# Third-layer masks on GpSimd, two loads of x ahead of a bias and an adjacency, more idle products and new instruction orders in a graph-attention kernel

**Trace summary.** One profiled execution on the slowest core, in us unless ns is written; L12 is line 12 of the kernel. 1 busy time (PEld: TensorE's weight loads), 2 busy tenths in 40 slices (PEclk: granted clock), 3 DMA queues, 4 the chain that ended last, 5 costly groups with the idle time before them and its releaser, 6 DMA issues.

```text
span 101.5 us, 2534 instructions; the slowest of 8 cores (100.1 to 101.5 us)
## 1 busy us (share of the span) xinstructions
PE 93.4 (92%) x701; PEld 79.3 (78%) x701; DVE 84.6 (83%) x345; ACT 79.7 (79%) x230; POOL 56.7 (56%) x94
## 2 busy tenths in 40 slices
PE   5999999999999999999999999999999999947840
PEld 1345877888899898999979899999999898734520
DVE  4408799979998799987599889889979999999870
ACT  5035009799999999988999959999859895989980
POOL 6230535686717968497956199980259075422600
PEclk9999999999999999999999999999999999999999
DMA  1988997994000000000000000000000001101042
GB/s 55 207 219 239 321 314 139 277 317 143 4 3 6 0 0 3 3 6 0 0 0 0 0 6 0 0 3 3 6 0 0 0 0 52 55 0 58 0 155 103
DMA packets 6493, 6.85 MB, mean 67 GB/s; under 512 B 592, under 2 KB 5840, under 8 KB 6480
## 3 DMA queue, kind: packets, MB, share of 16 engines
q1 hardware_dynamic: 6480, 6.69, 22.9%
HBM read 5.64 MB, written 1.05 MB: 66 GB/s over the span
## 4 chain that ended last, share of the span: by engine, by line
PE 63%; DVE 11%; DMA 8%; issue 7%; SPq 3%; ACT 3%; POOL 1%; DVEq 0%; ACTq 0%; POOLq 0%
PE bank L1022 15%; PE bank L1100 14%; PE bank L1000 12%; DMA x_in<-in_x 8%; PE bank L1028 8%; PE bank L1037 6%; PE bank L1080 2%; PE bank L1015 2%; PE bank L1143 1%; DVE p_d L901 1%; SPq L355 1%; PE bank L963 1%; DVE top_d L894 1%; DVE rest_d L888 1%; PE bank L988 1%
## 5 line engine op out<-in xcount | busy, mean ns | idle before, releaser
L452 POOL TENSOR_SCALAR s_b<-s_b,inv_b 128x256 f32<-128x256 f32 x32 | 16.0, 515 | 7.3 <-DVE inv_b L806 7.0
L1100 PE MATMUL bank<-pT_b,xl 128*128 128x128 f32 x128 | 16.4, 275 | 0.0
L546 ACT ACTIVATE s_b<-s_b,min_b 128x256 f32<-128x256 f32 x32 | 16.0, 513 | 0.1
L1100 PEld LDWEIGHTS bank<-pT_b,xl 128*128 128x128 f32 x128 | 15.4, 192 | 0.0
L440 POOL TENSOR_TENSOR h1T_lo<-h1T,h1T_hi 128x512 fp32r<-128x512 f32 x8 | 10.4, 1310 | 7.9 <-DVE h1T L817 7.8
L702 DVE CUSTOM_DVE_ANT_0 s_b<-bank,maskT 128x256 f32<-128x256 f32 x32 | 11.8, 419 | 0.7 <-ACT bank L558 0.5
L934 PE MATMUL bank<-zeros 128*128 128x512 bf16 x25 | 8.9, 508 | 1.2 <-DVE zeros L652 1.2
L521 ACT ACTIVATE pT_b<-bank 128x512 f32<-128x512 f32 x16 | 9.7, 612 | 0.4 <-PE bank L1000 0.4
L1000 PE MATMUL bank<-ident,s_b 128*128 128x128 f32 x64 | 10.0, 278 | 0.0
L1022 PE MATMUL bank<-w_hi,hT_hi_a 128*128 128x256 f32 (+1 forms) x32 | 9.4, 317 | 0.0
L558 ACT ACTIVATE bank<-bank 128x512 f32<-128x512 f32 x16 | 8.6, 591 | 0.1
(11 more groups left out here) (139 smaller groups left out, 284.7 us busy)
## 6 DMA issues: line engine op xcount, KB each, us to landing
x_in<-in_x SPq DMA_DIRECT2D x4, 256.0 KB, 7.7
adjT<-in_adj_turned SPq DMA_DIRECT2D x4, 256.0 KB, 9.7
adj_d<-in_adj SPq DMA_DIRECT2D x4, 256.0 KB, 9.5
out_x<-u_d SPq DMA_DIRECT2D x8, 128.0 KB, 2.0
s_b<-in_w SPq DMA_DIRECT2D x2, 256.0 KB, 5.4
u_b<-in_w_turned SPq DMA_DIRECT2D x1, 512.0 KB, 9.2
h1T<-in_w SPq DMA_DIRECT2D x1, 512.0 KB, 11.7
b_row<-in_b SPq DMA_DIRECT2D x1, 256.0 KB, 7.4
```

The costliest lines, as they stand in the source:

```text
L452: last = nc.gpsimd.tensor_scalar(s[:, n, h, :], s[:, n, h, :], inv_b[b % 2][:, n, h:h + 1], 1.0, ALU.mult, ALU.mult)
L546: last = nc.scalar.activation(dst[:, i, :], src[:, i, :], ACT.Exp, bias=bias[:, i:i + 1], scale=-1.0, accum_out=sums[:, i:i + 1])
L1100: last = nc.tensor.matmul(to, xl[b % 2][:, k, h * F:(h + 1) * F], pT_b[b % 2][:, n, h, k, :], start=(k == 0), stop=(k == KC - 1))
```

**Timings so far.**

| | before |
|---|---|
| two timed runs, us | 103.38 and 106.91, median 105.14 |
| profiled execution, its own time / its span, us | 103.32 / 101.5 |
| spans of the eight cores, us | 100.1 to 101.5 |
| granted TensorE clock, cores | 0.991 to 1.000 |
| busy share: PE, DVE, ACT, POOL | 92%, 83%, 79%, 56% |
| chain that ended last: PE, DVE, DMA, issue | 63%, 11%, 8%, 7% |
| store of a half, 128 KB, from issue to landing, median us | 2.0 |
| products of zeros (L934): busy us, number | 8.9, 25 |

**Reference program.**

```python
def gat_layer(x, mask, W, a_src, a_dst, bias, concat):       # layer 1: 4 heads of 128; layer 2: 1 head of 256
    xl = (x @ W).reshape(B, N, H, F)
    e = leaky_relu(asrc[:, :, None, :] + adst[:, None, :, :], 0.2)
    attn = softmax(where(mask[..., None], e, -1e9), axis=1)   # mask = (adj > 0) | eye
    out = einsum('bsdh,bshf->bdhf', attn, xl)
    ...
h = relu(layernorm(x))                                        # x: 32 x 256 x 256
x = x + gat_layer(elu(gat_layer(h, mask, W1, ...)), mask, W2, ...)
h = relu(layernorm(x))
Wh = h @ W                                                    # third layer, 256 x 256
e = leaky_relu(e_src[:, :, None] + e_dst[:, None, :])
attention = softmax(where(adj > 0, e, -9e15), axis=2)
kth = top_k(attention, 16)[..., -1:]
attention = where(attention < kth, 0, attention)
x = x + elu(attention @ Wh)
```

**Patch.** The masks of the third layer (`mask_d`) are made by GpSimd rather than VectorE. On the DMA queue x of batches 1 and 2 is loaded ahead of the first layer's bias and of batch 0's turned adjacency. Four steps of two products of zeros are added (ten steps of two in all): `warmT` among the last batch's steps, `warmV`, `warmW` and `warmU` behind the last of them; the old ones are moved. The lists of PE, DVE, ACT and POOL are ordered anew. The beginnings and ends of the lists that matter, and the rest of the diff:

```diff
     "pe": """
-        warmA@0 xnT_a0.0@0 xnT_a1.0@1 w1T@2,3 warmD@4 warmF@4 warmB@4 wa1@4 xlHA0.0@5 wa1T xlHA1.0@6 xlLA0.0
-        xlHB0.0@7 xlLB0.0 xlHB1.0@2 xlLB1.0 xlLA1.0 warmE@3 termsT_a.0@3 xnT_a0.1@0 warmG@4 xnT_a1.1@4
-        t_b.0@1,5,6,3 xlHB0.1@0 xlHA0.1@7 xnT_a0.2@4 warmC@2 xlHB1.1@2 xlLA0.1 xlLB0.1 xlLB1.1 wa2@1
...
+        warmA@0 w1T@0,1 xnT_a0.0@2 warmG@3 warmF@3 wa1@3 warmC@4 warmD@4 wa1T xnT_a1.0@4 xlHA0.0@5 xlHB0.0@6
+        xlLB0.0 xlHB1.0@7 xlLB1.0 xlLA0.0 xlHA1.0@0 termsT_a.0@1 xnT_a0.1@2 xlLA1.0 xnT_a1.1@3 t_b.0@4,6,5,7
+        warmB@1 xlHB0.1@1 xlHA0.1@2 warmE@0 wa2@0 xlHB1.1@4 xlHA1.1@6 xlLB0.1 xnT_a0.2@3 xlLA0.1 xlLB1.1
...
+        pT_d1.1@4 r_d.3@0,5 o_d1.1@6 pT_d0.2@3 o_d0.2@4 warmT@5 pT_d1.2@5 pT_d0.3@0 o_d1.2@3 pT_d1.3@2
+        o_d0.3@6 o_d1.3@4 warmV@5 warmW@5 warmU@5
     "dve": """
-        bn_a.0 aggr_a.0 less_a.0 w1_loA w1T_outB hT_lo_a0.0 w1_loB wa1_out bn_a.1 veps_a.0 wa1_lo hT_lo_a1.0
-        bn_a.2 aggr_a.1 less_a.1 parts_a0.0 parts_a1.0 aggr_a.2 xl_outA0.0 xl_outA1.0 less_a.2 negT.0
...
-        kept_d0.2 e_d0.3 top16_d1.2 elu_d0.1 e_d1.3 top8_d0.3 kept_d1.2 rest_d0.3 top8_d1.3 top16_d0.3
-        rest_d1.3 kept_d0.3 top16_d1.3 kept_d1.3 elu_d1.1 elu_d0.2 elu_d1.2 add_d0.3 elu_d0.3 add_d1.3
-        elu_d1.3
+        bn_a.0 aggr_a.0 veps_a.0 less_a.0 w1_loA w1T_outB hT_lo_a0.0 bn_a.1 wa1_out w1_loB aggr_a.1 wa1_lo
+        bn_a.2 hT_lo_a1.0 aggr_a.2 less_a.1 veps_a.1 veps_a.2 parts_a0.0 less_a.2 parts_a1.0 xl_outB0.0
...
+        top16_d1.2 e_d1.3 top8_d0.3 kept_d1.2 top8_d1.3 rest_d0.3 rest_d1.3 top16_d0.3 kept_d0.3 top16_d1.3
+        kept_d1.3 elu_d0.1 elu_d1.1 elu_d0.2 elu_d1.2 add_d0.3 elu_d0.3 add_d1.3 elu_d1.3
     "pool": """
...
+        norm_bB1.1 rstd_a.3 norm_bA1.1 xb_c.0 mask_d.0 xb_c.1 h1_lo0.1 h1_lo1.1 norm_bB0.2 norm_bA0.2
+        norm_bA1.2 w3_lo xn_d0.0 norm_bB1.2 mask_d.1 xn_d1.0 norm_bB0.3 norm_bA0.3 rstd_d.0 xn_d0.1 h1_lo0.2
+        h1_lo1.2 norm_bB1.3 norm_bA1.3 xn_d1.1 rstd_d.1 xb_c.2 xb_c.3 mask_d.2 h1_lo0.3 h1_lo1.3 xn_d0.2
+        xn_d1.2 add_d0.0 add_d1.0 rstd_d.2 xn_d0.3 xn_d1.3 rstd_d.3 mask_d.3 add_d0.1 add_d1.1 add_d0.2
+        add_d1.2
...
-WARM = {"warmA": 13, "warmB": 2, "warmC": 2, "warmD": 2, "warmE": 2, "warmF": 2, "warmG": 2}
+WARM = {"warmA": 13, "warmB": 2, "warmC": 2, "warmD": 2, "warmE": 2, "warmF": 2, "warmG": 2, "warmT": 2, "warmU": 2, "warmV": 2, "warmW": 2}
...
             sp.dma_start(att_sb[:], att).then_inc(in_att, 16)
+            load(1, x_in, x, in_x)
+            load(2, x_in, x, in_x)
+            sp.dma_start(b1_row[:], b1.rearrange("(o d) -> o d", o=1).to_broadcast([P, H * F])).then_inc(in_b1, 16)
             load(0, adjT, adj_turned, in_adjT)
-            load(1, x_in, x, in_x)
-            sp.dma_start(b1_row[:], b1.rearrange("(o d) -> o d", o=1).to_broadcast([P, H * F])).then_inc(in_b1, 16)
-            load(2, x_in, x, in_x)
             load(3, x_in, x, in_x)
...
+            def mask_d_step(b):
+
+                pool.wait_ge(in_adj[b], 16)
+                nc.gpsimd.tensor_scalar(mask_d[b][:], adj_d[b][:], 0.0, MASKED, ALU.is_le, ALU.mult).then_inc(mask_d_done, 1)
...
-            def mask_d_step(b):
-
-                dve.wait_ge(in_adj[b], 16)
-                nc.vector.tensor_scalar(mask_d[b][:], adj_d[b][:], 0.0, MASKED, ALU.is_le, ALU.mult).then_inc(mask_d_done, 1)
```

More of the change, by code:

```diff
@@ L35 @@
     "pe": """
-        warmA@0 xnT_a0.0@0 xnT_a1.0@1 w1T@2,3 warmD@4 warmF@4 warmB@4 wa1@4 xlHA0.0@5 wa1T xlHA1.0@6 xlLA0.0
-        xlHB0.0@7 xlLB0.0 xlHB1.0@2 xlLB1.0 xlLA1.0 warmE@3 termsT_a.0@3 xnT_a0.1@0 warmG@4 xnT_a1.1@4
-        t_b.0@1,5,6,3 xlHB0.1@0 xlHA0.1@7 xnT_a0.2@4 warmC@2 xlHB1.1@2 xlLA0.1 xlLB0.1 xlLB1.1 wa2@1
-        xlHA1.1@5 xnT_a1.2@3 xlLA1.1 pT_bA0.0@6 wa2T xlHB0.2@7 termsT_a.1@4 xlHB1.2@1 w2_sums@0
-        t_b.1@3,4,2,5 xlLB0.2 pT_bB0.0@6 o_bA0.0@0 xlLB1.2 pT_bA1.0@6 o_bB0.0 xlHA0.2@3 pT_bB1.0@4 xlLA0.2
@@ L41 @@
[L41 to L50, removed]
@@ L51 @@
-        whH1.2@3 whL1.2 pT_d0.1@6 pT_d1.1@5 r_d.2@1,7 xnT_d0.3@2 o_d0.1@4 xnT_d1.3@0 whH0.3@6 whL0.3
-        whH1.3@7 whL1.3 r_d.3@1,2 pT_d0.2@0 o_d1.1@3 o_d0.2@4 pT_d1.2@5 o_d1.2@2 pT_d0.3@0 pT_d1.3@1
-        o_d0.3@3 o_d1.3@5
+        warmA@0 w1T@0,1 xnT_a0.0@2 warmG@3 warmF@3 wa1@3 warmC@4 warmD@4 wa1T xnT_a1.0@4 xlHA0.0@5 xlHB0.0@6
+        xlLB0.0 xlHB1.0@7 xlLB1.0 xlLA0.0 xlHA1.0@0 termsT_a.0@1 xnT_a0.1@2 xlLA1.0 xnT_a1.1@3 t_b.0@4,6,5,7
+        warmB@1 xlHB0.1@1 xlHA0.1@2 warmE@0 wa2@0 xlHB1.1@4 xlHA1.1@6 xlLB0.1 xnT_a0.2@3 xlLA0.1 xlLB1.1
@@ new lines @@
+        pT_bA0.0@5 xnT_a1.2@7 wa2T xlLA1.1 xlHB0.2@2 xlLB0.2 termsT_a.1@3 pT_bB0.0@1 pT_bA1.0@5
+        t_b.1@4,0,7,3 xlHA0.2@6 o_bA0.0@1 o_bB0.0 xlHB1.2@5 xlLA0.2 pT_bB1.0@3 o_bA1.0@7 xlLB1.2 o_bB1.0
+        xnT_a0.3@3 w2_sums@0 pT_bB0.1@4 xl_cH0.0@6 pT_bA0.1@1 xl_cH1.0@0 termsT_a.2@7 xnT_a1.3@2 xl_cL0.0
+        xl_cL1.0 o_bA0.1@4 r_c.0@1 t_b.2@3,7,2,6 pT_bB1.1@0 pT_bA1.1@5 o_bB0.1 xlHB0.3@1 xlLB0.3 o_bA1.1@0
+        o_bB1.1 xlHB1.3@5 pT_c0.0@2 xlLB1.3 xlHA1.2@6 xlLA1.2 wa3@3 pT_c1.0@7 o_c0.0@2 xl_cH0.1@4 xl_cL0.1
@@ new lines @@
+        xl_cH1.1@0 xl_cL1.1 wa3T termsT_a.3@7 o_c1.0@2 r_c.1@6 pT_bA0.2@1 pT_bB0.2@3 xlHA0.3@7 pT_bA1.2@4
+        xlLA0.3 t_b.3@0,2,1,5 pT_c0.1@3 o_bA0.2@6 o_bB0.2 o_c0.1@4 pT_c1.1@7 o_bA1.2@3 pT_bB1.2@1 xnT_d0.0@5
+        o_c1.1@7 xlHA1.3@4 o_bB1.2 xnT_d1.0@1 xl_cH0.2@6 whH0.0@7 whL0.0 pT_bA0.3@5 whH1.0@0 xnT_d0.1@2
+        xlLA1.3 whL1.0 pT_bB0.3@1 xl_cL0.2 r_d.0@3,5 xl_cH1.2@4 xl_cL1.2 whH0.1@2 whL0.1 pT_bB1.3@1 r_c.2@5
+        pT_bA1.3@7 o_bA0.3@3 o_bB0.3 o_bA1.3@6 xnT_d1.1@0 pT_c0.2@5 o_bB1.3 whH1.1@7 pT_c1.2@1 whL1.1
@@ L54 @@
+        o_c0.2@0 r_d.1@4,5 xl_cH0.3@3 xl_cL0.3 xl_cH1.3@6 xl_cL1.3 pT_d0.0@5 pT_d1.0@2 r_c.3@0 o_c1.2@4
+        o_d0.0@1 xnT_d0.2@3 pT_c0.3@5 o_d1.0@0 pT_c1.3@2 o_c0.3@4 xnT_d1.2@5 o_c1.3@6 whH0.2@2 whL0.2
+        whH1.2@3 whL1.2 xnT_d0.3@4 pT_d0.1@1 r_d.2@5,0 whH0.3@7 xnT_d1.3@6 o_d0.1@2 whL0.3 whH1.3@1 whL1.3
+        pT_d1.1@4 r_d.3@0,5 o_d1.1@6 pT_d0.2@3 o_d0.2@4 warmT@5 pT_d1.2@5 pT_d0.3@0 o_d1.2@3 pT_d1.3@2
+        o_d0.3@6 o_d1.3@4 warmV@5 warmW@5 warmU@5
     """,
     "dve": """
-        bn_a.0 aggr_a.0 less_a.0 w1_loA w1T_outB hT_lo_a0.0 w1_loB wa1_out bn_a.1 veps_a.0 wa1_lo hT_lo_a1.0
@@ L77 @@
-        rest_d1.3 kept_d0.3 top16_d1.3 kept_d1.3 elu_d1.1 elu_d0.2 elu_d1.2 add_d0.3 elu_d0.3 add_d1.3
-        elu_d1.3
+        bn_a.0 aggr_a.0 veps_a.0 less_a.0 w1_loA w1T_outB hT_lo_a0.0 bn_a.1 wa1_out w1_loB aggr_a.1 wa1_lo
+        bn_a.2 hT_lo_a1.0 aggr_a.2 less_a.1 veps_a.1 veps_a.2 parts_a0.0 less_a.2 parts_a1.0 xl_outB0.0
+        xl_outA0.0 xl_outB1.0 bn_a.3 negT.0 hT_lo_a0.1 xl_outA1.0 e_bA0.0 e_bA1.0 e_bB0.0 inv_bA0.0
+        hT_lo_a1.1 wa2_out e_bB1.0 inv_bA1.0 parts_a0.1 xl_outA0.1 inv_bB0.0 hT_lo_a0.2 parts_a1.1
@@ new lines @@
+        xl_outB0.1 xl_outB1.1 wa2_lo hT_lo_a1.2 xl_outA1.1 aggr_a.3 parts_a0.2 negT.1 less_a.3 negT.2
+        inv_bB1.0 e_bB0.1 e_bB1.1 e_bA0.1 e_bA1.1 inv_bB0.1 parts_a1.2 inv_bA0.1 xl_outA0.2 h1_b0.0 h1_b1.0
+        xl_outB0.2 inv_bB1.1 b2_less veps_a.3 ends_c0.0 hT_lo_a0.3 inv_bA1.1 ends_c1.0 hT_lo_a1.3 xl_outB1.2
+        e_c0.0 e_bB0.2 e_bB1.2 e_c1.0 e_bA0.2 e_bA1.2 h1_b0.1 inv_c0.0 h1_b1.1 inv_c1.0 wa3_out y_c0.0
+        bn_d0.0 parts_a0.3 inv_bB0.2 xl_outA1.2 inv_bA0.2 aggr_d0.0 parts_a1.3 ends_c0.1 ends_c1.1
@@ new lines @@
+        xl_outB0.3 inv_bA1.2 wa3_lo y_c1.0 bn_d1.0 xl_outB1.3 e_c0.1 aggr_d1.0 e_c1.1 negT.3 less_d0.0
+        inv_c0.1 inv_bB1.2 xl_outA0.3 e_bB0.3 e_bB1.3 e_bA0.3 inv_c1.1 y_c0.1 bn_d0.1 aggr_d0.1 less_d1.0
+        inv_bB0.3 h1_b0.2 veps_d.0 y_c1.1 less_d0.1 inv_bA0.3 bn_d1.1 hT_lo_d0.0 e_bA1.3 hT_lo_d1.0 h1_b1.2
+        aggr_d1.1 ends_d0.0 inv_bB1.3 ends_d1.0 xl_outA1.3 hT_lo_d0.1 e_d0.0 e_d1.0 inv_bA1.3 ends_c0.2
+        top8_d0.0 ends_c1.2 top8_d1.0 veps_d.1 less_d1.1 rest_d0.0 rest_d1.0 e_c0.2 top16_d0.0 ends_d0.1
@@ new lines @@
+        e_c1.2 top16_d1.0 kept_d0.0 hT_lo_d1.1 inv_c0.2 h1_b0.3 ends_d1.1 h1_b1.3 e_d0.1 y_c0.2 e_d1.1
+        bn_d0.2 top8_d0.1 kept_d1.0 ends_c0.3 aggr_d0.2 ends_c1.3 less_d0.2 top8_d1.1 inv_c1.2 rest_d0.1
+        rest_d1.1 e_c0.3 y_c1.2 e_c1.3 bn_d1.2 aggr_d1.2 less_d1.2 top16_d0.1 kept_d0.1 inv_c0.3 top16_d1.1
+        hT_lo_d0.2 veps_d.2 y_c0.3 inv_c1.3 bn_d0.3 hT_lo_d1.2 aggr_d0.3 less_d0.3 y_c1.3 ends_d0.2 bn_d1.3
+        kept_d1.1 aggr_d1.3 ends_d1.2 less_d1.3 elu_d0.0 hT_lo_d0.3 veps_d.3 elu_d1.0 e_d0.2 e_d1.2
@@ L79 @@
+        hT_lo_d1.3 top8_d0.2 ends_d0.3 rest_d0.2 top8_d1.2 ends_d1.3 top16_d0.2 rest_d1.2 kept_d0.2 e_d0.3
+        top16_d1.2 e_d1.3 top8_d0.3 kept_d1.2 top8_d1.3 rest_d0.3 rest_d1.3 top16_d0.3 kept_d0.3 top16_d1.3
+        kept_d1.3 elu_d0.1 elu_d1.1 elu_d0.2 elu_d1.2 add_d0.3 elu_d0.3 add_d1.3 elu_d1.3
     """,
     "act": """
-        w1_hiA w1_hiB hT_hi_a0.0 w1T_outA hT_hi_a1.0 wa1_hi terms_a.0 hT_hi_a0.1 hT_hi_a1.1 l_bA.0 l_bB.0
-        p_bA0.0 w2_hi hT_hi_a0.2 p_bB0.0 hT_hi_a1.2 wa2_hi p_bB1.0 terms_a.1 p_bA1.0 pT_outA0.0 w2s_out
@@ L83 @@
```

(27 more changed lines are left out.)

**Outcome.** Change in run time: +1.0%.

| | before | after |
|---|---|---|
| median of all timed runs, us | 103.59 (12 runs, 102.5 to 106.91) | 104.23 (13 runs, 104.02 to 113.56) |
| ratio after / before, with its 95% interval | | 1.0102 [1.0064, 1.0140] |
| profiled execution, its own time / its span, us | 103.32 / 101.5 | 104.14 / 102.4 |
| spans of the eight cores in it, us | 100.1 to 101.5 | 100.7 to 102.4 |

The kernel is 1.0% slower, about 1.05 us. The ratio leaves out executions in which a die ran longer at a lowered clock or that were over 1.5% above the fastest of their kernel; the medians don't, which is why they lie closer together.

A forecast was written before the change was run, and what follows sets the result against it. It took arrivals and the W1 chain to bind up to about 20 us, TensorE to about 79, VectorE's top-16 chain after; 103.3 - 0.5 - 0.1 = 102.7 us, 102.9 with some of a disturbed run, range 101.3 to 105.0.

The forecast's parts named there:

- The start: Up to about 20 us: with x earlier, TensorE's 0.58 us wait before the first score terms goes; 0.5 us saved.
- The middle: About 20 to 79 us: masks leave VectorE, which does not bind there, for GpSimd at 1.0 us each; 0 booked.
- The tail: Last 20 us: one 0.4 us output step leaves the way to the last `kept_d`; 0.1 us saved.
- The store wait: Tail: the moved step's store frees the `u_d` buffer at about 97.6, not before 97.24 us, returning 0.3 of 0.4 us.
- The zero products: Behind the last attention: the six zero products run beside the closing steps and the store; no cost booked.
- The way to slower that was named: 50 to 75 us: GpSimd masks delay `norm_b` and `h1_lo`, TensorE dry 0.6 us per mask, plus store wait: 105.6 us.

**Why the prediction was right or wrong.**

The forecast was a gain of about 0.6 us, "within 2%" as the likeliest outcome. The kernel came out within 2%, but on the slow side: ratio 1.0102 [1.0064, 1.0140]. That it stayed within the stated 101.3 to 105.0 us owes to the width of that range; the direction was wrong.

**The main cause of the measured outcome** are two waits that the new order put in. They account for 0.71 of the 1.20 us that were lost on the cores; what is said here of the cores is the median of eight in one profiled execution, from the second score terms at about 23 us to the last output step. (1) A mask of 1.93 us on GpSimd stands directly ahead of the low half of the first layer's output for batch 3, for which TensorE waits; with the masks back on VectorE the changed kernel's cores ended 0.54 us earlier. (2) An output step moved behind the last top-16 step, so that its store had not landed when its buffer was wanted; with four buffers instead of two the cores ended 0.36 us earlier. Undoing both took the ratio to the old kernel, each time beside it, from 1.0102 to 0.9951 [0.9909, 0.9992]. In one series of runs the kernel took 104.19 us with four buffers alone, 104.28 with the masks back alone and 103.62 with both, so both have to go; the shares of each come from one execution of each kernel.

The other 0.49 us lies in the new order as a whole: with both waits undone it reaches the last output step of the second attention (`y_c`) 0.83 us sooner, needs 1.12 us more from there to the last step that keeps the top 16 (`kept_d`) and 0.21 more to the end. In those 1.12 us the `kept_d` of half 0, batch 3 takes 0.93 instead of 0.47 us, where a GpSimd addition starts 0.08 us ahead of it and not together with it, and the last `kept_d` follows it by 1.30 us and not 0.85. These 0.46 us are about what is left, but this was read from the traces: no run took the collision away, so that it is the cause of the rest is not shown.

Point by point:

- **The start, 0.5 us saved: too large.** The wait for x did go (statistics of batch 2 at 11.80 us, not 12.51), but it had been 0.29 us on the slowest core and 0.04 us or less on five of the eight. The first score terms were turned 0.15 us sooner, and over eight cores those of batch 1 were copied out (the second `terms_a`) at 22.94 against 22.98 us. The last bits of W1 were ready when before. The forecast also had the projections of the A halves move behind the terms; only one low product did (`xlLA1.0`).
- **The middle, 0: the mechanism was half seen, the size was off.** That relief of VectorE buys little there held: between the second `terms_a` and the last `y_c` its busy time fell from 54.6 to 52.2 us and its idle time rose from 6.5 to 8.5; the stretch got 0.35 us shorter. But a mask on GpSimd was put at 1.0 us, by a one-scalar operation on f32, and takes 1.93. And GpSimd's room was read from a stretch's total, where the question is what stands directly behind the mask: the third one cost 0.5 us ahead of the low half of the first layer's output (`h1_lo`), a cost that the forecast put at nothing. With the masks on GpSimd in the old kernel the third cost nothing, as 4.3 us were free at that place; there the cores ended 0.51 us later, and 0.45 of it had come by the fourth score terms, behind the first mask, which stood ahead of a step of batch 3's normalisation. The masks had taken VectorE 2.8 us in all, not about 2.
- **The tail, 0.1 us saved: the step that failed.** From the last `y_c` to the last output step the cores took 1.54 us longer. The forecast took one output step of 0.4 us off the way to the last `kept_d` and let the rest of VectorE's list be. The list had changed there too: between the last `y_c` and the last `kept_d` stood three steps more (`kept_d1.1`, `ends_d0.2`, `elu_d0.0`) and one less, and one `kept_d` took 0.93 instead of 0.47 us beside a GpSimd addition. That stretch took 11.16 us instead of 10.18, with VectorE full in both (11.12 and 10.05 us busy). It is not a loss of 1 us by itself: with four buffers, the masks on VectorE and the three steps moved ahead of the last `y_c`, the stretch got 0.28 us shorter, the last `y_c` came 1.11 us later and the kernel got 0.83 us slower on its cores. What counts is VectorE's busy and idle time over the whole, and the forecast had not compared the lists step by step. It also ended TensorE's full stretch at about 79 us; the page of the old kernel has it at 90% or more up to 88 us, so both engines were nearly full there.
- **The store wait, 0.3 us: right in kind and size.** That a late output step keeps its buffer until its store has landed was found by the landing time of 2.0 us. It measured 0.36 us with the masks on GpSimd and 0.17 with them back.
- **The zero products, no cost: not contradicted.** They were in the kernel with both waits undone, at a ratio of 0.9951; the six at the end ran from 97.89 to 99.35 us beside the last output steps. They were not taken out in a run of their own.
- **The way to slower that was named** (masks hold up `h1_lo`, and the store wait adds to it) is what happened in kind, in one place of four; the kernel lost 1.05 us instead of 2.3, and the two waits are only a part of it. It had been given a chance of 0.10 at over 2%.
